# DLRM tower on one core: the first fourteen result columns collected, turned and stored at once; ScalarE's last pair loads moved

## The diff under test

The results of units 1 to 7 are gathered in `y_sb` (128 x 14). After layer 3 of unit 7 TensorE transposes them, ScalarE copies the 14 x 128 block from PSUM to `y_t`, and SyncE stores it in one transfer; the stores of single columns are gone. ScalarE's `last_packs` goes ahead of `h2_out` of unit 7.

```diff
-        y_sb = sb("y_sb", [P, TILES], f32)
+        y_sb = sb("y_sb", [P, TILES - HALVES], f32)
+        y_t = sb("y_t", [TILES - HALVES, P], f32)
...
+        y_turned_spot = grams[0:TILES - HALVES, 1, UNIT:UNIT + P]
...
 # SyncE
-            def store(u):
-                sp.wait_ge(y_ready, u + 1)
-                for h in range(HALVES):
-                    at = u * UNIT + h * P
-                    sp.dma_start(y_out[at:at + P, :], y_sb[:, u * HALVES + h:u * HALVES + h + 1]).then_inc(y_stored, 16)
...
-                if u > 1:
-                    store(u - 2)
-            store(UNITS - 2)
+            sp.wait_ge(y_turned_out, 1)
+            sp.dma_start(y_out[0:(UNITS - 1) * UNIT, :].rearrange("(t p) c -> t (p c)", p=P), y_t[:, :])\
+              .then_inc(y_stored, 16)
             sp.wait_ge(y_ready, UNITS)
             sp.dma_start(y_out[(UNITS - 1) * UNIT:UNITS * UNIT, :].rearrange("b c -> c b"), y_row).then_inc(y_stored, 16)
-            sp.wait_ge(y_stored, ((UNITS - 1) * HALVES + 1) * 16)
+            sp.wait_ge(y_stored, 2 * 16)
...
 # ScalarE
                     bottom_high(u)
+                    last_packs()
                     h2_out(u - 1)
-            last_packs()
             y_columns(UNITS - 2)
+            act.wait_ge(y_turned, 1)
+            nc.scalar.activation(y_t[:, :], y_turned_spot, ACT.Copy).then_inc(y_turned_out, 1)
             pairs_high(UNITS - 1)
...
 # TensorE
             def layer3_row(u):
+                pe.wait_ge(y_turned_out, 1)
...
             layer3(UNITS - 2)
+            pe.wait_ge(y_ready, UNITS - 1)
+            nc.tensor.transpose(y_turned_spot, y_sb[:, :], ident[:, :]).then_inc(y_turned, 1)
```

More of the change, by code:

```diff
@@ L231, in dlrm_tower @@
         y_ready = sem("y_ready")
+        y_turned = sem("y_turned")
+        y_turned_out = sem("y_turned_out")
         y_stored = sem("y_stored")
```

## What the kernel has to compute

```python
e = jnp.stack([tbl_t[ids[:, t]] for t in range(26)], axis=1)          # 2048 x 26 x 128
x = jnp.concatenate([bottom_output[:, None, :], e], axis=1)           # 2048 x 27 x 128
gram = jnp.einsum('bfd,bgd->bfg', x, x)
z = gram[:, TRIU_I, TRIU_J]                                           # 351 pairs a sample
h = jnp.concatenate([z, bottom_output], axis=1)                       # 2048 x 479
h = jnp.maximum(h @ W_top1 + b_top1, 0.0)                             # 512
h = jnp.maximum(h @ W_top2 + b_top2, 0.0)                             # 256
y = h @ W_top3                                                        # 2048 x 1
```

## Where the time went without the edit

| | before |
|---|---|
| median of 3 runs | 385.61 us (385.32 to 386.68) |
| the profiled execution's own time | 383.62 us |
| its span, first to last instruction | 381.8 us |
| mean granted TensorE clock | 0.969 |
| TensorE busy | 347.7 us (91%) |
| VectorE, ScalarE, GpSimd busy | 252.3, 175.5, 251.3 us |
| transfers of `y_sb` to `y` | 14, 0.5 KB each |

### Profiler output for the unedited kernel

The page is one execution under the profiler, slowest core; times in us unless marked ns, Lnnn a source line. Parts: engine busy times, 40 slices in busy tenths (PEclk is TensorE's granted clock), DMA queues, the critical chain, the costliest instruction groups (busy, mean ns, idle before and its releaser), DMA issues.

```text
span 381.8 us, 10150 instructions
## 1 busy us (share of the span) xinstructions
PE 347.7 (91%) x4348; PEld 337.8 (88%) x4348; DVE 252.3 (66%) x284; ACT 175.5 (46%) x317; POOL 251.3 (66%) x264
## 2 busy tenths in 40 slices
PE   1577976999999999999999999999999999999827
PEld 1476866999999999999999999999999999999826
DVE  5877938796649962896549773896369664982211
ACT  3464341555354445445444544454454544453414
POOL 6778778777777777777777777777777777500000
PEclk9998975999999999999999999999999999999969
DMA  7984542442243224652258224831355215700400
GB/s 197 231 217 131 170 91 51 128 107 55 52 131 104 57 57 116 108 62 55 56 148 76 61 58 125 97 69 51 82 142 54 55 52 138 71 6 3 111 5 2
DMA packets 23483, 34.14 MB, mean 89 GB/s; under 512 B 10270, under 2 KB 17007, under 8 KB 23439
## 3 DMA queue, kind: packets, MB, share of 16 engines
q0 software_dynamic: 8192, 16.79, 22.8%
q1 hardware_dynamic: 15117, 16.62, 17.3%
q10 hardware_dynamic: 130, 0.08, 0.2%
HBM read 27.93 MB, written 5.55 MB: 88 GB/s over the span
## 4 chain that ended last, share of the span: by engine, by line
PE 53%; POOL 31%; issue 10%; DMA 4%; ACT 1%; ACTq 0%; DVE 0%; DVEq 0%; POOLq 0%
POOL emb L353 31%; PE turned L630 11%; PE turned L629 11%; PE grams L710 9%; PE layer L647 5%; PE turned L610 4%; PE layer L648 4%; PE layer L649 4%; DMA emb<-tbl,idx 2%; DMA arena<-scratch 2%; PE layer L600 1%; PE grams L699 1%; PE id_bank L600 0%; DMA idx<-ids_large 0%; ACT arena L422 0%
## 5 line engine op out<-in xcount | busy, mean ns | idle before, releaser
L353 POOL DMA_INDIRECT emb<-tbl,idx x256 | 250.4, 978 | 79.0 <-issue 76.2
L629 PE MATMUL turned<-hot,tab_hi 125*128 125x256 f32 x656 | 167.7, 294 | 0.3 <-ACT xt L390 0.3
L630 PE MATMUL turned<-hot,tab_lo 125*128 125x256 f32 x656 | 163.5, 287 | 0.0
L390 ACT ACTIVATE xt<-turned 128x256 f32<-128x256 f32 (+1 forms) x152 | 99.6, 697 | 101.9 <-PE turned L630 92.0
L505 DVE TENSOR_TENSOR hot<-layer,row_f 125x1024 fp32r<-125x1024 f32 (+1 forms) x104 | 117.1, 1175 | 34.6 <-PE turned L630 33.4
L629 PEld LDWEIGHTS turned<-hot,tab_hi 125*128 125x128 f32 x656 | 128.5, 196 | 0.6 <-ACT xt L390 0.6
L630 PEld LDWEIGHTS turned<-hot,tab_lo 125*128 125x128 f32 x656 | 128.8, 196 | 0.0
L505 DVE TENSOR_TENSOR hot<-id_bank,row_f 125x1024 fp32r<-125x1024 f32 x64 | 74.4, 1214 | 21.9 <-PE id_bank L600 20.3
L710 PE MATMUL grams<-xt 128*53 128x52 f32 x2048 | 60.3, 220 | 3.1 <-ACT arena L396 1.7
L710 PEld LDWEIGHTS grams<-xt 128*53 128x53 f32 x2048 | 56.5, 135 | 7.1 <-ACT arena L396 1.9
L610 PE MATMUL turned<-ident,emb 128*128 128x128 f32 x256 | 40.1, 280 | 15.6 <-DMA emb<-tbl,idx 15.5
(11 more groups left out here) (79 smaller groups left out, 287.0 us busy)
## 6 DMA issues: line engine op xcount, KB each, us to landing
scratch<-arena SPq DMA_DIRECT2D x32, 169.0 KB
emb<-tbl,idx POOLq DMA_INDIRECT x256
arena<-tbl SPq DMA_DIRECT2D x9, 448.0 KB
bot_in<-bottom SPq DMA_DIRECT2D x8, 128.0 KB, 6.3
arena<-scratch SPq DMA_DIRECT2D x8, 78.0 KB
arena<-scratch SPq DMA_DIRECT2D x8, 72.0 KB
arena<-tbl SPq DMA_DIRECT2D x1, 560.0 KB
arena<-w_top SPq DMA_DIRECT2D x1, 512.0 KB, 4.1
```

What stands on the lines that cost most here:

```text
L353: pool.indirect_dma_start(emb[:, slot, i, :], None, tables[e], bass.IndirectOffsetOnAxis(ap=idx[:, tile, e:e + 1], axis=0),).then_inc(gath ...
L390: nc.scalar.activation(dst, src, ACT.Copy).then_inc(xt_ready, 1)
L629: nc.tensor.matmul(out, tab_hi[:, part], one, start=(c == 0), stop=False)
L630: last = nc.tensor.matmul(out, tab_lo[:, part], one, start=False, stop=(c == CH[t] - 1))
```

## Measured

Faster: a run takes 1.7% less time than it did.

| | before | after |
|---|---|---|
| median, same chip, 4 runs each | 385.47 us (384.41 to 386.68) | 379.19 us (377.65 to 380.74) |
| ratio | | 0.983, 95% interval 0.980 to 0.987 |
| the profiled execution's own time, its span | 383.62, 381.8 us | 380.74, 378.8 us |
| mean granted TensorE clock | 0.969 | 0.973 |
| span from the third store into scratch on (148.50, 150.91 us) | 233.30 us | 227.89 us |

The account below looks back on a forecast made before the run. TensorE was taken to set the pace up to the last unit, whose pair loads then bound the end. Terms 2.65 + 0.8 + 1.0 = 4.4 us took 385.6 to 381.2 us, range 379.2 to 383.6.

Parts of the forecast that it names:

- landing term: Last unit's pair loads: ScalarE's issued 2.65 us earlier, landing some 0.8 us earlier still without column stores; together 3.4 us.
- the end hung on the last pairs: Last 25 us: the chain waits 6.96 us for the last unit's pair transfer, until about 368.7 us.
- ScalarE could issue its loads at the same time as SyncE: Last unit: ScalarE is free at 357.93 us instead of issuing from 360.58; SyncE issues from 357.65.
- the earlier issue: Last unit: ScalarE's four pair loads, put ahead of the layer 2 outputs, come 2.65 us sooner.
- the absence of the stores: Last unit: without 4-byte column stores beside the loads, the pairs land an estimated 0.8 us earlier still.
- The clock term: Layer 1 of the last unit: clock probably stays high, 16 matmuls save 0.09 us each, 1.4 us, 1.0 counted.
- Their removal gains nothing there: Units before the last: TensorE sets the pace, column stores hang on SyncE alone, so dropping them gains nothing.
- The added wait, transposition and copy: End of the last unit: done by about 364 us, ahead of the pairs, costing nothing on the path.
- the way to no gain: Last pairs' landing hangs on SyncE's five loads or fixed transfer time; time near 385.5 us; within 0.5% had 0.12.

## Review

### Why the time fell by 6.3 us and not by the 4.4 us foretold

The main cause: the last unit's pair loads no longer run among stores of 4-byte values. Counted from the first matmul of layer 2 of unit 7 to ScalarE's split of the last pairs into high parts, the wait for the pairs fell from 11.39 to 6.22 us, and the rest of the run to the end stayed as long (13.06 and 13.21 us). From the issue of the last of the nine loads until all had landed it took 6.96 us beside the column stores, and 1.78 us when those of units 6 and 7 were held back with nothing else changed. The step of the prediction that failed is the size of this landing term; two more terms, the clock and the stores in mid-run, were wrong in opposite directions.

- That the end hung on the last pairs, and that ScalarE could issue its loads at the same time as SyncE: right. Counted from that matmul they were issued 2.97 us sooner; 2.65 us had been foretold.
- The term that was mis-sized is the landing: 2.65 us for the earlier issue and 0.8 us for the absence of the stores, 3.4 us together; it measured 5.17 us. The 0.8 us was an estimate with no row behind it, and no run shows it: without the stores, and with the issue as late as before, the wait fell by 5.12 us. The 6.96 us of transfer were taken as a price of the loads, when 5.2 us of them came from the stores beside them. Nor do the two parts add up. With the collected store alone, the loads issued as late as before, the wait was 6.27 us and the kernel took 0.976 of the time before (0.970 to 0.982). With the column stores of units 6 and 7 left in place and those of the earlier units out (their results left unwritten), moving ScalarE's loads gave 378.97 us against 385.28 us without the move. Either part can take the loads out of the stores' way; the other then adds 0.05 us (whole change against the collected store alone) to 0.16 us (all columns held back, with and without the move).
- How four stores of 0.5 KB hold up a landing: in the Trainium skill, "DMA: Bandwidth & Descriptors", section "Queues, rings and completion order", the increment of a DMA's semaphore lands only after every earlier write of the same DMA engine, across its queues. By that rule a load is reported as landed only after the column stores' writes that go ahead of it on the same DMA engine, whichever of the two queues they came from. The traces agree in the main: before, the DMA engines moved nothing from 366 us on, and the pairs were still waited for until 368.74; 6.96 us passed beside the stores, 1.78 us without them, and the wait for the pairs was 6.06 us where the loads went first and the stores followed at once. There is one exception: in the profiled run of the kernel with the loads moved and all column stores in place, 385.57 us long, every load was issued ahead of the column stores of units 6 and 7, and still one landed only 6.91 us after the last issue. Which write a load waited for no profile here shows, so this mechanism is argued; that the stores beside the loads cost the time is shown. That it is the 4-byte size of their values is argued too, since no run put stores of whole rows there.
- The clock term, 1.0 us for a clock that stays high, was wrong: it came to nothing. TensorE was idle for only 0.3 us ahead of the transposition and 1.2 us behind it, the granted clock fell to its lower level (1.2 of 2.4 GHz) all the same, in the microsecond from 367 us on, and layer 1 stepped at 0.21 instead of 0.12 us. With matmuls of no use added in these gaps the clock stayed at 1.00, and from layer 2 of unit 7 to the end the run was 1.26 us shorter.
- "Their removal gains nothing there", said of the stores of the earlier units, was wrong as well. In the three profiled kernels that store the columns of unit 1 in mid-run, the third and fourth stores into scratch lie 42.17, 43.27 and 45.36 us apart, and 41.77 or 41.78 us in the seven that don't; after 149 us a gathered tile was waited for 0.2, 1.3 and 1.9 us in the three, and in the seven none was. Leaving out the stores of units 1 to 5 (their results stay unwritten) and nothing else gave 385.28 us against 387.20 us, 0.992 of the time before (0.988 to 0.995). In the trace that the forecast was read from, this wait was only 0.2 us.
- The added wait, transposition and copy were said to be done ahead of the pairs. They were not quite free: the pairs had landed when the copy of the turned columns ended, so the split waited for these, by at most the 0.5 us between the end of the copy of the columns and the start of the split.
- That the landing might hang on SyncE's five larger loads or on a fixed transfer time, the way to no gain: refuted. With the issue of all nine loads unmoved and only the stores beside them gone, the transfer took 1.78 us.

The sum by measured terms is 5.17 us for the landing, less 0.15 us behind it, plus in mid-run 1.9 us (by medians of 385.28 and 387.20 us) to 3.2 us (by the ratio of 0.992): 6.9 to 8.2 us, and the measured interval is 5.1 to 7.6 us (0.980 to 0.987 of 385.47). The range ended at 379.2 us and the median was 379.19 us; that they lie so close is luck, since a clock term that was too high made up for part of what the landing and the mid-run lacked.

### What to carry to other kernels

A store of one value per partition is many tiny writes (fourteen such stores came with 2002 more packets under 512 B), and here its price was paid by the transfers in flight beside or behind it. Look for such stores next to a transfer that something waits for, and turn the data so that it leaves in whole rows, or hold the stores back until the transfer has landed. Issuing the transfer first can do as well, but with stores right behind it it was not safe: one trace shows a wait of 6.06 us for the pairs, another 8.69 us. When a transfer in the chain takes several times as long as the same kind of transfer elsewhere in the trace, ask what else is on the DMA engines, and whether they move anything at all while it is waited for, before taking its length as given. And two changes that cure the same wait are not to be summed.

### What the runs showed of the hardware that was not expected

- The nine loads of the last pairs had all landed 1.78 us after the last issue when no column store was near, and 6.96 to 7.29 us after it beside four column stores of 0.5 KB. In the kernel before no packet was on the DMA engines in the last 2.7 us of this.
- Behind fourteen column stores, the store of one row of 1 KB was waited for 1.8 and 3.4 us in two kernels instead of 0.8 us.
- TensorE was idle for 0.3 and 1.2 us with one transposition between, and the granted clock fell, at a time when TensorE was at work again; with the gaps filled by 14 matmuls it did not fall.
